# An early-fusion layer on one core: the numerator moves from GpSimd to VectorE, and steps of three engines change places

## The diff under test

GpSimd no longer makes the numerator. Its function for the powers is split in two, in the same order as before, and the first half of the coefficients in a step now waits until y (the output of L945) is there. VectorE makes the numerator behind the second bias, with waits for the scan and the query sum; in the steps without rows it makes the product of key and value before the query map. In the steps with rows ScalarE makes the exponential of the queries between the two copies of z3 and their ReLU ahead of the copy of z1, and TensorE transposes z1 ahead of the first half of the second product.

```diff
--- before.py
+++ after.py
@@ -382,20 +382,29 @@
 
             def powers(t, buf, r):
 
+                power_products(t, r, (0, 1))
+                power_sum(t, buf, r)
+
+            def power_products(t, r, parts):
+
                 q = rows_of(t)
                 lo = [tab[:, i, 0, q, :].unsqueeze(2).to_broadcast([P, TP, 8, 8]) for i in range(2)]
                 mid = [tab[:, i, 1, q, :].unsqueeze(3).to_broadcast([P, TP, 8, 8]) for i in range(2)]
                 n = 12 * (t - 1) + 3 * r
-                a0, b0, a1, b1_, op = ((mid[0], lo[0], mid[1], lo[1], SUB), (mid[0], lo[1], mid[1], lo[0], ADD))[r]
-                if not is_static(t) or t > 1 or r > 0:
+                factors = (((mid[0], lo[0]), (mid[1], lo[1])), ((mid[0], lo[1]), (mid[1], lo[0])))[r]
+                if 0 in parts and (not is_static(t) or t > 1 or r > 0):
                     wait_apart(pool, low_prod, n)
-                nc.gpsimd.tensor_tensor(prod[0], a0, b0, MULT).then_inc(low_prod, 1)
-                nc.gpsimd.tensor_tensor(prod[1], a1, b1_, MULT).then_inc(low_prod, 1)
+                for i in parts:
+                    nc.gpsimd.tensor_tensor(prod[i], factors[i][0], factors[i][1], MULT).then_inc(low_prod, 1)
+
+            def power_sum(t, buf, r):
+
+                n = 12 * (t - 1) + 3 * r
                 wait_apart(pool, low_prod, n + 2)
                 if r == 0 and (not is_static(t) or t > 1):
                     pool.wait_ge(k_mm, t - 1)
                 nc.gpsimd.tensor_tensor(low[:, buf, r, :, :].rearrange("p q (j i) -> p q j i", i=8),
-                                        prod[0], prod[1], op).then_inc(low_prod, 1)
+                                        prod[0], prod[1], (SUB, ADD)[r]).then_inc(low_prod, 1)
 
             def coefs(t, buf, r):
 
@@ -455,13 +464,12 @@
                     if is_static(s) and s == 2:
                         pool.wait_ge(tables_ready, 1)
                     powers(s + POOL_LEAD, 1 - half, 0)
-                if has(s, 1):
-                    numerator(s + 1)
                 if more:
                     powers(s + POOL_LEAD, 1 - half, 1)
                 if has(s, 0):
                     rstd(s, ve3, ve3_ready, rstd3, rstd3_ready)
                 if more:
+                    pool.wait_ge(y_ready, s + 1)
                     coefs(s + POOL_LEAD, 1 - half, 0)
                 if has(s, 1):
                     deviation2(s + 1)
@@ -562,6 +570,14 @@
                     nc.scalar.activation(eqk[:, i, :], src[:, :], ACT.Exp).then_inc(exps_ready, 1)
                     nc.scalar.activation(src[:, :], src[:, :], ACT.Relu).then_inc(exps_ready, 1)
 
+            def query_exp(t):
+                act.wait_ge(q_done, t + 1)
+                nc.scalar.activation(eqk[:, 0, :], ps_q[:, :], ACT.Exp).then_inc(exps_ready, 1)
+
+            def query_relu(t):
+                act.wait_ge(q_done, t + 1)
+                nc.scalar.activation(ps_q[:, :], ps_q[:, :], ACT.Relu).then_inc(exps_ready, 1)
+
             def norm1_apply(t, half):
                 act.wait_ge(shift1_ready, t + 1)
                 if not is_static(t) or t > 0:
@@ -624,12 +640,17 @@
                     z3_out(s - 1, 0)
                 if has(s, 1):
                     exps(s + 1, (0,))
+                if has(s, 1) and rows:
+                    query_exp(s + 1)
                 if has(s, -1):
                     z3_out(s - 1, 1)
+                if has(s, 1) and rows:
+                    query_relu(s + 1)
                 if has(s, 0):
                     z1_out(s)
-                if has(s, 1):
-                    exps(s + 1, (1,))
+                if has(s, 1) and not rows:
+                    query_exp(s + 1)
+                    query_relu(s + 1)
                 if has(s, 2):
                     norm1_apply(s + 2, half)
                 if rows:
@@ -890,6 +911,12 @@
                 dve.wait_ge(den_clipped, t + 1)
                 V.reciprocal(den_inv, den_inv).then_inc(dinv_ready, 1)
 
+            def numerator_here(t):
+
+                dve.wait_ge(scanned, 2 * t + 2)
+                dve.wait_ge(qs_ready, t + 1)
+                V.tensor_tensor(by_seg(eqk[:, 0, :]), by_seg(eqk[:, 0, :]), scan_out[0], MULT).then_inc(num_ready, 1)
+
             def divide(t):
                 dve.wait_ge(spread_done, t + 1)
                 dve.wait_ge(num_ready, t + 1)
@@ -970,9 +997,12 @@
                 if has(s, 1):
                     key_map(s + 1)
                     running_sum(s + 1, 1)
+                    if not rows:
+                        key_value(s + 1)
                     query_map(s + 1)
                     query_sum(s + 1)
-                    key_value(s + 1)
+                    if rows:
+                        key_value(s + 1)
                 if has(s, 0):
                     bias1(s, 0)
                 if has(s, 1):
@@ -980,6 +1010,8 @@
                     invert(s + 1)
                 if has(s, 0):
                     bias1(s, 1)
+                if has(s, 1):
+                    numerator_here(s + 1)
                 if has(s, -1):
                     residual2(s - 1, 1 - half)
                 if has(s, 1):
@@ -1206,8 +1238,11 @@
                     rows_mm(s + K_LEAD, 1 - half)
                 if has(s, -1):
                     transpose_z3(s - 1, 1)
+                if has(s, 0) and rows:
+                    transpose_z1(s)
+                if has(s, -1):
                     second_product(s, (0, 1))
-                if has(s, 0):
+                if has(s, 0) and not rows:
                     transpose_z1(s)
                 if has(s, -1):
                     second_product(s, (2,))
```

## What the kernel has to compute

```python
h = concatenate([ssm_kernel(x, ...), txt], axis=1)          # rows of 512
q, k, v = split(layernorm(h) @ w_qkv);  q, k = phi(q), phi(k)   # phi(z) = elu(z) + 1
running_kv, running_ksum = decay_scan(k * v), decay_scan(k)     # along the tokens, per head
den = clip(sum(q * running_ksum, per head), 1e-6, None)
h = h + (q * running_kv / den) @ w_out                          # q * running_kv: the numerator
z = gelu(bitlinear(layernorm(h), w1, b1))                       # activations rounded to 8 bits
h = h + bitlinear(layernorm(z, gamma, beta), w2, b2)
```

## Baseline

| | before |
|---|---|
| median of 3 runs | 709.35 us (707.55 to 709.77) |
| profiled execution: own time, span | 708.07 us, 706.3 us |
| PE (TensorE) busy | 589.9 us (84%) |
| DVE (VectorE) busy | 544.4 us (77%) |
| ACT (ScalarE) busy | 422.5 us (60%) |
| POOL (GpSimd) busy | 385.4 us (55%) |
| a step with `more`: L938 at 224.01 and 252.43 us | 28.42 us |
| a step with `rows` alone: first L1081 at 434.12 and 460.87 us | 26.75 us |
| a step without rows: L932 at 578.88 and 604.26 us | 25.38 us |
| between 160 and 400 us, L945 of VectorE waits for L431 of GpSimd | 14.4 us in 9 waits, 1.6 at most |
| between 160 and 400 us, L864 of VectorE waits for L563 of ScalarE | 8.9 us in 8 waits, 1.1 at most |

### Profiler output for the unedited kernel

The page is one execution under the profiler, slowest core; times in us unless marked ns, Lnnn a source line. Parts: engine busy times, 40 slices in busy tenths (PEclk is TensorE's granted clock), DMA queues, the critical chain, the costliest instruction groups (busy, mean ns, idle before and its releaser), DMA issues. The chain is left out here.

```text
span 706.3 us, 12949 instructions
## 1 busy us (share of the span) xinstructions
PE 589.9 (84%) x4800; PEld 439.0 (62%) x4800; DVE 544.4 (77%) x791; ACT 422.5 (60%) x545; POOL 385.4 (55%) x381
## 2 busy tenths in 40 slices
PE   2128784899999999999999999999999999998544
PEld 2128573577676777776767777777766867766211
DVE  6989579678778788787787877877977888786742
ACT  1466663545757657567575575676676686676542
POOL 1067967988788778887888788122022122211110
PEclk9557798699999999999999999999999999999776
DMA  6960132001111011011110110111000000100000
GB/s 219 408 253 13 32 135 90 16 16 31 31 31 31 24 23 31 27 30 30 30 30 15 30 33 29 32 32 31 16 19 27 24 22 15 30 16 0 16 15 12
DMA packets 29554, 34.28 MB, mean 49 GB/s; under 512 B 18020, under 2 KB 19428, under 8 KB 28620
## 3 DMA queue, kind: packets, MB, share of 16 engines
q1 hardware_dynamic: 28940, 30.37, 14.1%
q10 hardware_dynamic: 576, 3.41, 1.3%
HBM read 24.07 MB, written 10.96 MB: 50 GB/s over the span
## 5 line engine op out<-in xcount | busy, mean ns | idle before, releaser
L1141 PEld LDWEIGHTS bank_qk<-xT,wqkv_sb 128*128 128x128 f32 x1344 | 156.8, 194 | 10.3 <-issue 10.3
L1141 PE MATMUL bank_qk<-xT,wqkv_sb 128*128 128x128 f32 x1344 | 160.3, 278 | 0.8 <-ACT xT L553 0.8
L601 ACT ACTIVATE arena<-arena,small 128x1024 f32<-128x1024 f32 x42 | 49.9, 1234 | 117.0 <-DVE small L956 117.0
L1155 PE MATMUL bank<-w2T,arena 128*128 128x512 bf16 x336 | 87.0, 395 | 5.4 <-ACT arena L587 5.4
L1169 PE MATMUL bank_pair<-w1T,arena 128*128 128x512 bf16 x336 | 82.1, 389 | 3.8 <-DVE arena L927 2.4
L1141 PE MATMUL bank<-xT,wqkv_sb 128*128 128x128 f32 x672 | 84.1, 279 | 0.0
L1196 PE MATMUL bank<-wout_sb,arena 128*128 128x512 f32 x168 | 79.7, 619 | 3.2 <-DVE arena L897 3.2
L1141 PEld LDWEIGHTS bank<-xT,wqkv_sb 128*128 128x128 f32 x672 | 79.1, 194 | 0.5 <-issue 0.5
L420 POOL TENSOR_TENSOR small<-small 128x1 f32<-128x1 f32 x42 | 15.8, 376 | 115.8 <-DVE small L907 90.4
L945 DVE SCALAR_TENSOR_TENSOR arena<-arena,small 128x2048 f32<-128x2048 f32 x21 | 59.1, 2816 | 24.2 <-POOL small L431 24.2
L431 POOL TENSOR_TENSOR small<-small 128x1 f32<-128x1 f32 x63 | 34.8, 553 | 65.7 <-DVE small L940 62.4
(11 more groups left out here) (160 smaller groups left out, 1128.6 us busy)
## 6 DMA issues: line engine op xcount, KB each, us to landing
h_sb<-token_rows SPq DMA_DIRECT2D x21, 256.0 KB
out_dram<-arena SPq DMA_DIRECT2D x20, 256.0 KB
arena<-in_L_ffn_w_dram SPq DMA_DIRECT2D x1, 4096.0 KB, 17.5
arena<-in_L_ffn_w_dram SPq DMA_DIRECT2D x2, 2048.0 KB, 14.9
token_rows<-kst SPq DMA_DIRECT2D x16, 256.0 KB, 2.6
wqkv_sb<-in_L_attn_w_qkv_dram SPq DMA_DIRECT2D x1, 3072.0 KB, 24.7
token_rows<-in_txt_dram SPq DMA_DIRECT2D x1, 1232.0 KB
w1T<-in_x_dram SPq DMA_DIRECT2D x1, 1024.0 KB, 6.4
```

What stands on the lines that cost most here:

```text
L601: nc.scalar.activation(part, part, ACT.Identity, bias=half_up, scale=sc3).then_inc(z3_ready, 1)
L1141: ins = nc.tensor.matmul(bank[:, f * P:(f + 1) * P], wqkv_sb[:, k, w0 + f * P:w0 + (f + 1) * P], xT[:, k, :], start=(k == 0), stop=(k == D ...
L1155: ins = nc.tensor.matmul(ps_o[:, :], yqT[:, f, :], w2T[:, f, :], start=(f == 0), stop=(f == FC - 1))
```

## On the chip

Change in run time: -1.4%.

| | before | after |
|---|---|---|
| median, ratio of after to before | 709.48 us | 698.79 us, 0.9856 (95% interval 0.9836 to 0.9876) |
| profiled execution: own time, span | 708.07, 706.3 us | 698.24, 696.5 us |
| POOL busy | 385.4 us | 332.2 us |
| a full step (with `more`): (L938 of step 10 - L938 of step 1) / 9; after: L965 | 28.45 us | 27.31 us |
| a step without rows: (L938 of step 18 - L938 of step 13) / 5; after: L965 | 25.40 us | 25.86 us |

The kernel is 1.4% faster, 10.7 us by the medians and 9.8 us by the two spans. The lines have moved: L397 is now L406 (low), L431 is L440 (root), L938 and L945 are L965 and L972, the second bias L927 is L954, the division L897 is L924, the mean L932 is L959, and the numerator is L918.

What follows compares the result with a forecast made beforehand. VectorE's chain through the third layer norm was taken to bound the full steps, with TensorE's chain of 26.75 us a step as floor. Sum: 709.35 - 12.5 + 0.6 + 5.5 = 703 us, range 695.5 to 709.5.

Steps and rivals of the forecast that it cites:

- VectorE's chain through the third layer norm sets the pace of the full steps: Steps 0 to 10, 28.4 us each: VectorE's chain was said to set the pace while GpSimd prepares later row tiles' operands.
- the wait for y is worth 0.80 us a step: Steps 0 to 10: coefficients held back until L945 is done, so it runs alone, 2.35 us for 3.15; 0.80 us gained.
- The root comes 0.94 us earlier: Wait before L945: GpSimd without the numerator (1.19 us and a scan wait) ends the powers earlier; about 0.94 us a step.
- The earlier ReLU is worth nothing more in a full step: Before L864: most of the 1.1 us wait goes, but VectorE only draws level with TensorE's chain of 26.75 us a step.
- The numerator costs 0.6 us in a full step: Behind VectorE's second bias: 0.6 us charged in steps 0 to 12 against the 1.74 us gain a step.
- 0.8 us more in each of six or seven steps without rows, +5.5 us: Steps of 25.4 us, no slack before the mean: numerator 0.68 us, key-value product ahead of query map some 0.15 us.
- The 0.6 us charged to the two steps ahead of these: Steps 11 and 12: some 0.6 us lost, added to the forecast sum.
- Eleven full steps gain: Full steps 0 to 10: 11 x (1.74 - 0.6) = 12.5 us gained.
- The strongest way to the other side: Moved products slow VectorE's second scan and reduction as much as L945; gain 0.3 us a step, about 712 us; slower 0.14.
- At best 696 us: Best case for the whole kernel: TensorE's floor gives 1.6 us a step and about 696 us.

## Review

### Why the prediction was right in sign and too small

The main cause of the measured 10.7 us is one line: GpSimd waits for y ahead of the coefficients, so its products no longer run beside VectorE's scale-and-shift over 2048 columns, which takes 2.35 us instead of 3.15 in each of the first eleven steps. Put into the kernel before alone, this wait gave 698.98 us from 708.72; taken out of the changed kernel alone, it left 708.19 against 708.1 us before, no gain at all. By their intervals (0.9881, 0.9842 to 0.9921, and 0.9856, 0.9836 to 0.9876) the one line and the whole change cannot be told apart. In the traces this line alone makes ten full steps 8.0 us shorter, (450.96 - 166.88) - (443.13 - 167.01), of 10.0 us between the two spans; most of the rest, 1.9 us, lies in steps 18 and 19, where this line does nothing (see below).

The forecast was 703 us (695.5 to 709.5); measured were 698.79 us. Point by point:

- *VectorE's chain through the third layer norm sets the pace of the full steps, and the wait for y is worth 0.80 us a step.* Right in kind and size: every run with this wait has the operation at 2.35 us, every run without it at 3.15 us, and the step follows to within 0.01 us.
- *The root comes 0.94 us earlier, because GpSimd is rid of the numerator.* The size was right (the wait fell from 1.60 to 0.66 us), the reason too narrow. With the numerator back on GpSimd but the new orders on ScalarE and TensorE kept, the wait was 0.66 us as well; with the old orders but the numerator on VectorE, again 0.66 us; with neither, 1.60 us. Either of the two is enough to end the wait for GpSimd. Only the numerator's move gains the time too: with it back on GpSimd the operation before the root was slowed instead, and from its start to the start of the operation behind the root it was 3.79 us, against 4.01 before and 3.07 with the change.
- *The earlier ReLU is worth nothing more in a full step.* Right: with the old orders on ScalarE and TensorE a full step took 27.38 us for 27.31. What was not forecast is that these orders save most of their 2.5 us (698.79 for 701.27) in the first step, which takes 31.76 us for 34.22 but begins 0.64 us later.
- *The numerator costs 0.6 us in a full step.* Right within 0.1 us: the step fell by 28.45 - 27.31 = 1.14 us, where the two gains make 1.74, and with the numerator moved ahead of the second bias it was 0.51 us shorter (26.80). So the earlier root and the numerator nearly cancel in the full steps, by 0.94 against 0.60, and what is left pays for the later steps.
- *0.8 us more in each of six or seven steps without rows, +5.5 us.* This is the term that failed. The step grew by 0.46 us (25.40 to 25.86). The next operation starts 0.60 us after the numerator, not 0.68, since neighbours on VectorE overlap; and the key-value product ahead of the query map cost next to nothing: from the first wide operation of the third layer norm to the next second bias it is 601.76 - 579.13 = 22.63 us before and 593.35 - 570.70 = 22.65 after, not 0.15 more. Over the six steps from step 12 to step 18 the traces differ by about 2.9 us. The 0.6 us charged to the two steps ahead of these were 0.5.
- *Eleven full steps gain.* Ten did, (450.96 - 166.88) - (440.86 - 167.85) = 11.1 us. The first did not: the second step's layer norm starts at 167.85 for 166.88. VectorE waited 3.84 us for the root there, but it had come 1.6 us earlier, and the operation behind the root starts at 142.34 for 142.63. Its lead was 1.1 us at the next attention residual (147.43 for 148.52) and 0.1 at the second bias (164.06 for 164.13), as VectorE waited 0.35 and 1.12 us for TensorE ahead of the two biases; then the numerator came, which took 1.19 us.
- Steps 18 and 19, near the end, took 2.0 us less (51.16 for 53.18 us). TensorE's granted clock differs there. In the kernel before it was 0.50, its lower level of 1.2 GHz, from 651 to 654 us, behind 3 us in which TensorE was busy for 2.04; the eight matmuls ahead of the second bias took 2.92 us and VectorE waited 1.63 us for them. In the changed kernel the clock was 1.00 (2.4 GHz) at that place, and it was 1.89 and 0.60 us. In step 19 the low stretch lasted further into the step, a mean clock of 0.57 for 0.63 between 8 and 20 us from its start. The kernel before with the wait for y alone, whose instructions in these steps are those of before, has 1.89 us and 51.31 us there; so this gain is not the work of the new orders. What made the clock fall where it did is not shown.
- *The strongest way to the other side: the moved products slow other operations on VectorE.* It did not happen with the reduction (2.29 us beside the moved products, as before) nor with the second scan (1.5 to 1.6 us in the steps from the third on, 1.77 before), but it is what took the expected gain when the numerator went back to GpSimd: there the powers reached into the operation before the root, which took 3.06 us instead of 2.35.
- *At best 696 us.* This bound does not follow from the forecast's own sum: 1.6 us in each of eleven steps makes 709.35 - 17.6 + 0.6 + 5.5 = 697.9 us.

The Trainium skill, SBUF — State Buffer, section "Who interferes with whom", has the rule behind the main cause: a VectorE instruction with two SBUF inputs contends with a GpSimd instruction that reads SBUF, the one that issues first holds the shared ports for the whole instruction, and a VectorE instruction with at most one SBUF input does not contend outside the two-port modes. The traces agree. The scale-and-shift has two SBUF inputs and went from 2.35 to 3.15 us behind a product that had started 0.07 us earlier, while the product behind it took 3.12 us instead of 1.07; the reduction, with one input, kept 2.29 us beside the same products. By this rule the order of starts decides who pays, and that showed too: a GpSimd operation that started 0.26 us after VectorE's took 3.21 us and left VectorE its 2.35, one that started 0.36 us before it kept 1.28 us and VectorE took 3.06. The listed start of one pair can mislead: in the first step before, VectorE's operation began while a product was ending, and the next product, listed 0.05 us behind it, kept its 1.07 us while VectorE took 3.27.

### What to carry to other kernels

When an engine off the critical path works beside the one on it, look in the timeline for an operation on the critical engine that is longer than its twins elsewhere, and for what starts just before it; a wait that moves the other engine's work behind it can be worth more than any rearrangement. Work taken over by the critical engine belongs into a gap where that engine already waits: the kernel took 698.8 us with the numerator behind the second bias and 688.6 us with it ahead. Reorderings that ship together should be run one by one, since here one of them carried the gain and two of the others nearly cancelled.

### What was not expected of the hardware

How long a collision lasts depends on who starts first by fractions of a microsecond, and the later one pays nearly the rest of the other's time: 0.8 us for VectorE behind one product of 1.07 us, 2.05 us for GpSimd's product behind VectorE's operation (3.12 for 1.07 us). VectorE's numerator, with both inputs in SBUF, was doubled the same way, from 0.68 to 1.35 us beside GpSimd's products, without any cost in time as long as it stood in a gap. Neighbouring operations on VectorE start 0.60 us apart where each is listed with 0.68 us, so the pitch and not the length is the price of one more.
